# Raw weights in buffers of their own, earlier loads of W1 and of the first four graphs, and more products of ones ahead of the first graph

## The diff under test

The raw weights C1, C2, C3 and w get buffers of their own in place of the lanes' tmp; v_row shares w_row's buffer, the bias tiles b2 and c3 are loaded once and broadcast, the buffer `fourth` goes, and the four blocks of hidden activations share raw_W1 and raw_W2. W1 is the first load, W2 the fifth of the weights, and the graphs and x of lanes 0 to 3 are loaded ahead of most weights. The column sums of W2 and WT and the row of v move from lane 3's banks into those of lanes 0 and 1, behind the step Upre1 of that lane; the step X1 of lanes 0 and 1 waits for them in the first round. TensorE multiplies ones 24 times at the start, and seven times more behind lane 0's first K. The turns of all engines are written anew for the set-up and the first round, and remain as they were from there on.

```diff
-FIRST_PRODUCTS = 10
+FIRST_PRODUCTS = 24
+SECOND_PRODUCTS = 7
...
-ONCE_SP = """dW2, dbet, dgam, db1, da, dW1, dC1, dc1, db2, dC3, dw, dC2, dw0, dWT, dc3, dc2"""
-TURNS_SP = """w w a1 w a0 x0 x1 w w w w w w w w w w a2 x2 a3 x3 w w w H0 G0 H1 G1 H2 G2 t0 b0 a0 t1 b1 H3 G3 x0 o0 a1 t2
-    b2 H0 G0 x1 t3 o1 b3 a2 H1 G1 x2 t0 o2 b0 a3 H2 G2 x3 t1 o3 b1 a0 H3 G3 x0 t2 o0 b2 a1 H0 G0 x1 t3 o1 b3 a2
+ONCE_SP = """dW1, dgam, dbet, db1, dW2, db2, dc1, dC1, dC2, dc2, dc3, dC3, dWT, dw0, da, dw"""
+TURNS_SP = """w w a0 x0 a1 x1 w w w a2 x2 w a3 x3 w w w w w w w w w w H0 G0 H1 G1 H2 G2 H3 G3 t0 b0 t1 b1 a0 x0 a1 o0 t2
+    b2 x1 o1 H0 G0 t3 b3 a2 H1 G1 x2 t0 o2 b0 a3 H2 G2 x3 t1 o3 b1 a0 H3 G3 x0 t2 o0 b2 a1 H0 G0 x1 t3 o1 b3 a2
...
-TURNS_PE = """ww00000011 0w0221w101 0121002221 3210010020 0100312002 0011211230 0101011033 1130113220 0220011221
-    1122333020 1232302011 0011330223 3222330330 0112330031 3122112200 1330033300 1001122300 1102023322
+TURNS_PE = """001101000w 220w121233 10221w2001 1012022113 20w0302013 1010130031 1010210021 2131133002 0003312120
+    1121200220 0122333113 0011302000 2302332201 0103320103 3122112200 1330033300 1001122300 1102023322
...
-ONCE_SC = """W1h, C1h, C3h, C2h, WTh, wh"""
-TURNS_SC = """00000ww10w 11w2011002 23ww102231 0211331002 2200012000 3011210011 0031202111 0000303320 1122112301
+ONCE_SC = """W1h, C1h, C2h, C3h, WTh, wh"""
+TURNS_SC = """w001100101 1201223202 30w0w233w3 1121022102 w1w2003011 0012320110 0313011321 0000232101 1120000102
...
-ONCE_DV = """gh, wcol, bb, W1l, centre, W2h, b2half, W2l, cWT, wsub, va, vs, vrow, vsum, vc"""
-TURNS_DV = """w00ww0000w ww110ww020 02000111ww 1ww31ww3w2 2212011210 0101202220 2120113133 3102000001 0022203210
+ONCE_DV = """W1l, gh, b2half, wcol, centre, W2h, W2l, bb, wsub, va, cWT, vs, vrow, vsum, vc"""
+TURNS_DV = """0w011w0000 1111202w10 300w32222w 0w00w12w11 2w22112022 1w3w333100 020111w3w1 ww02223210 3331330000
...
-TURNS_GP = """0000w1110w w221123w00 220w333031 0101022011 2001021210 0001121203 3000121300 1132322133 1100122301
+TURNS_GP = """0001110122 201232w33w 33w0011022 10w012w120 0211013300 0132110020 3021131010 0020031223 1111130022
...
-        v_row = sb("v_row", [P, F])
+        v_row = w_row
...
-        b2_t = sb("b2_t", [P, T, F])
-        c3_t = sb("c3_t", [P, T, F])
+        b2_t = sb("b2_t", [P, F])
+        c3_t = sb("c3_t", [P, F])
...
-        fourth = sb("fourth", [P, TH, F])[:, :, :]
...
-        raw_C = [tmp[n][:, :, :] for n in range(3)]
-        raw_w = tmp[3][:, :, :]
+        raw_C = [sb(f"raw_C{n + 1}", [P, T, F])[:, :, :] for n in range(3)]
+        raw_w = sb("raw_w", [P, T, F])[:, :, :]
...
-        wa_scratch = hid[LANES - 1][:, 0:T, :]
-        h_turned = [v.rearrange("p a b -> p (a b)")[:, 0:FH] for v in (raw_W1, fourth, raw_W2, raw_WT)]
+        wa_scratch = raw_C[0]
+        h_turned = [v.rearrange("p a b -> p (a b)")[:, i * FH:(i + 1) * FH] for v in (raw_W1, raw_W2) for i in range(2)]
...
             def w2_sums():
+                pe.wait_ge(*after("Upre1", 0, Round(0)))
                 pe.wait_ge(halves_set, 1)
                 pe.wait_ge(loaded["W2"], 16)
...
-                        last = nc.tensor.matmul(ps[3][:, 0, 2 * m:2 * m + 2], raw_W2[:, k, m * P:(m + 1) * P],
+                        last = nc.tensor.matmul(ps[0][:, 1, 2 * m:2 * m + 2], raw_W2[:, k, m * P:(m + 1) * P],
...
             def wt_sums():
-                pe.wait_ge(centred, 1)
-                pe.wait_ge(bb_set, 1)
+                pe.wait_ge(*after("Upre1", 1, Round(0)))
...
-                    if q == 3:
-                        pe.wait_ge(centred, 1)
-                        pe.wait_ge(bb_set, 1)
-                        pe.wait_ge(wt_centred, 1)
-                        pe.wait_ge(v_laid, 1)
                 product(banks(q), (HT[q],), BH[q], T, N + 2, passes=((0, 0),), stop=False).then_inc(pe_done[q], 1)
+
+            def work_on_ones(times):
+                for _ in range(times):
+                    nc.tensor.matmul(ps[3][:, 0, 0:P], ones[:, :], ones[:, :], start=True, stop=True)
 
             def k_end(q, it):
                 pe.wait_ge(*after("BHl", q, it))
                 product(banks(q), (HT[q],), BH[q], T, N + 2, passes=((0, 1),), start=False).then_inc(pe_done[q], 1)
+                if it.first and q == 0:
+                    work_on_ones(SECOND_PRODUCTS)
...
             pe.wait_ge(ones_set, 1)
-            for _ in range(FIRST_PRODUCTS):
-                nc.tensor.matmul(ps[3][:, 0, 0:P], ones[:, :], ones[:, :], start=True, stop=True)
+            work_on_ones(FIRST_PRODUCTS)
...
                 if it.first:
                     pool.wait_ge(b2_halved, 1)
-                    pool.wait_ge(low_set[f"C{q + 1}" if q < 3 else "w"], 1)
-                    if q == 3:
-                        pool.wait_ge(wa_set, 1)
```

More of the change, by code:

```diff
@@ L274, in graph_layers @@
         h_parts = [[v[:, :, P:2 * P].rearrange("p k (a b) -> p k a b", a=S) for v in big[q]] for q in range(LANES)]
-        h_crossed = [v.rearrange("p a b -> p (a b)")[:, FH:2 * FH] for v in (raw_W1, fourth, raw_W2, raw_WT)]
+        h_crossed = h_turned
         h_home = [h_crossed[q].rearrange("p (a k b) -> p k a b", a=S, b=B) for q in range(LANES)]
@@ L326, in load_w @@
                 sp.dma_start(raw_w[P - 1:P, 1, :], w[P:P + 1, :]).then_inc(loaded["w"], 16)
[L328 to L332, removed]
             def store(q, it):
@@ L361, in _ @@
                 "dW2": load("W2", raw_W2, tiles(W2T, TH)), "dgam": load("gam", gam[:, :], gamma),
-                "dbet": load("bet", bet[:, :], beta), "db2": load_twice("b2", b2_t, over_rows(b2, F)),
+                "dbet": load("bet", bet[:, :], beta), "db2": load("b2", b2_t[:, :], over_rows(b2, F)),
                 "dC1": load("C1", raw_C[0], tiles(C1, T)), "dc1": load("c1", c1_t[:, :], c1),
                 "dC2": load("C2", raw_C[1], tiles(C2, T)), "dc2": load("c2", c2_t[:, :], c2),
-                "dC3": load("C3", raw_C[2], tiles(C3, T)), "dc3": load_twice("c3", c3_t, over_rows(c3, F)),
+                "dC3": load("C3", raw_C[2], tiles(C3, T)), "dc3": load("c3", c3_t[:, :], over_rows(c3, F)),
                 "dWT": load("WT", raw_WT, tiles(WT, 2 * T)), "dw": load_w, "dw0": load("w_row", w_row[:, :], over_rows(w[P, :], F)),
@@ L402, in start @@
                     weights_split(it, *weights)
+                    if name == "X1" and it.first and q in (0, 1):
+                        for bank_read in ((centred, bb_set) if q == 0 else (wt_centred, v_laid)):
+                            pe.wait_ge(bank_read, 1)
                     for step in first_waits:
@@ L425, in w2_rows @@
                     for t in range(T):
-                        last = nc.tensor.transpose(ps[3][:, s, t * P:(t + 1) * P],
+                        last = nc.tensor.transpose(ps[0][:, 1, s * F + t * P:s * F + (t + 1) * P],
                                                    w2_columns[:, s, t:t + 1].to_broadcast([P, P]), ident[:, :])
@@ L430, in wt_sums @@
             def wt_sums():
-                pe.wait_ge(centred, 1)
-                pe.wait_ge(bb_set, 1)
+                pe.wait_ge(*after("Upre1", 1, Round(0)))
                 pe.wait_ge(loaded["WT"], 16)
                 for k in range(T):
-                    last = nc.tensor.matmul(ps[3][:, 0, 0:F], ones[:, :], raw_WT[:, k, :], start=(k == 0),
+                    last = nc.tensor.matmul(ps[1][:, 1, F:2 * F], ones[:, :], raw_WT[:, k, :], start=(k == 0),
                                             stop=(k == T - 1))
@@ L440, in v_transpose @@
                 pe.wait_ge(const_set, 2)
-                pe.wait_ge(centred, 1)
-                pe.wait_ge(bb_set, 1)
+                pe.wait_ge(wt_centred, 1)
                 pe.wait_ge(v_summed, 1)
                 for t in range(T):
-                    last = nc.tensor.transpose(bank[3][1][:, 0, t * P:(t + 1) * P],
+                    last = nc.tensor.transpose(bank[1][1][:, 0, t * P:(t + 1) * P],
                                                vcol[:, t:t + 1].to_broadcast([P, P]), ident[:, :])
@@ L784, in halve_b2 @@
             def halve_b2():
-                dve.wait_ge(loaded["b2"], 16 * T)
-                nc.vector.tensor_scalar(b2_t[:, :, :], b2_t[:, :, :], 0.5, None, ALU.mult).then_inc(b2_halved, 1)
+                dve.wait_ge(loaded["b2"], 16)
+                nc.vector.tensor_scalar(b2_t[:, :], b2_t[:, :], 0.5, None, ALU.mult).then_inc(b2_halved, 1)
             def w1_low():
@@ L800, in w2_sums_away @@
                 dve.wait_ge(w2_summed, 1)
-                summed = ps[3][:, 0, 0:2 * T].rearrange("p (t s) -> p t s", s=2)
+                summed = ps[0][:, 1, 0:2 * T].rearrange("p (t s) -> p t s", s=2)
                 nc.vector.tensor_scalar(w2_columns[:, 0, :], summed[:, :, 0], -1.0 / FH, None, ALU.mult)
@@ L806, in beta_w2 @@
                 dve.wait_ge(w2_turned, 1)
-                nc.vector.tensor_copy(bb_t[:, :], ps[3][:, 1, 0:F]).then_inc(bb_set, 1)
```

(26 more changed lines are left out.)

## What the kernel has to compute

```python
def layer(x, f): return layernorm(x + f(x))            # no gain, no bias
# adj: [256, 256], about 6% of it and the diagonal set; w0 = adj[0, :]
# 1 hypergraph: H = adj != 0, Dn = 1 / (H @ w0), Be = 1 / H.sum(0)
conv(x, W, b) = Dn * (H @ (Be * (H.T @ (x @ W.T)))) + b
f1(x) = conv(LN(relu(conv(x, W1, b1))) * gamma + beta, W2, b2) + x    # 256 -> 512 -> 256
# 2 graph convolution, three times
f2(x) = adj @ (relu(adj @ (relu(adj @ (x @ C1) + c1) @ C2) + c2) @ C3) + c3
# 3 mean of neighbours
f3(x) = relu(concat(x, (adj @ x) / deg) @ WT)
# 4 attention on one score per node
y = x @ w; s = y @ a; A = leaky(8 * tanh((s_i + s_j) / 8)); A = exp(A) * adj
f4(x) = (A / A.sum(-1) * adj.sum(-1)) @ x @ w
```

## The kernel as it stood

| what | value |
|---|---|
| median of 3 runs | 890.04 us (887.67 to 893.32) |
| profiled execution, its own time | 892.4 us |
| its span | 890.0 us |
| mean granted TensorE clock | 0.987 |
| TensorE busy | 860.2 us (97%) |
| VectorE busy | 739.1 us (83%) |
| ScalarE busy | 678.8 us (76%) |
| GpSimd busy | 656.3 us (74%) |

### One profiled run, no edit

The page is one execution under the profiler, slowest core; times in us unless marked ns, Lnnn a source line. Parts: engine busy times, 40 slices in busy tenths (PEclk is TensorE's granted clock), DMA queues, the critical chain, the costliest instruction groups (busy, mean ns, idle before and its releaser), DMA issues.

```text
span 890.0 us, 18561 instructions
## 1 busy us (share of the span) xinstructions
PE 860.2 (97%) x6638; PEld 828.5 (93%) x6638; DVE 739.1 (83%) x2263; ACT 678.8 (76%) x1351; POOL 656.3 (74%) x758
## 2 busy tenths in 40 slices
PE   6999999999999999999999999999999999989985
PEld 5889999999999999999999999999999999988985
DVE  4867888888889988888988888898888889867597
ACT  4656778778887778788787878878778887666775
POOL 4866767777887767887777788777778877676865
PEclk7899999999999999999999999999999999999999
DMA  7210222121222211122221112222111223211111
GB/s 210 86 36 25 83 72 84 63 69 52 69 84 84 85 60 63 46 84 84 84 83 61 62 47 83 84 84 84 60 59 50 85 84 96 71 36 60 49 49 47
DMA packets 73213, 63.58 MB, mean 71 GB/s; under 512 B 4386, under 2 KB 64546, under 8 KB 73122
## 3 DMA queue, kind: packets, MB, share of 16 engines
q1 hardware_dynamic: 73122, 62.41, 21.5%
HBM read 37.23 MB, written 25.17 MB: 70 GB/s over the span
## 4 chain that ended last, share of the span: by engine, by line
PE 77%; DVE 7%; ACT 5%; DMA 5%; POOL 3%; issue 2%; SPq 0%; ACTq 0%; DVEq 0%; POOLq 0%
PE ps L390 59%; PE ps L512 8%; PE ps L578 4%; PE ps L587 4%; DMA raw_WT<-h_blocks 1%; PE ps L521 1%; DMA raw_W<-in_W1T_dram 1%; ACT cur L658 1%; DMA hid<-blocks 1%; DVE stats L937 1%; DMA h_blocks<-raw_WT 1%; POOL op_low L1117 1%; PE ps L619 1%; ACT op_high L720 1%; POOL big_low L1117 1%
## 5 line engine op out<-in xcount | busy, mean ns | idle before, releaser
L1117 POOL TENSOR_TENSOR rows_low<-cur,rows_high 128x512 fp32r<-128x512 f32 x128 | 154.1, 1204 | 66.0 <-ACT rows_high L675 58.7
L1198 POOL TENSOR_TENSOR small<-small,minus_half 128x2 f32<-128x2 f32 x160 | 111.1, 695 | 75.5 <-DVE small L946 73.9
L720 ACT ACTIVATE op_high<-ps 128x512 fp32r<-128x512 f32 x160 | 94.8, 593 | 92.8 <-PE ps L587 61.6
L1117 POOL TENSOR_TENSOR op_low<-hid,op_high 128x512 fp32r<-128x512 f32 x96 | 123.6, 1293 | 16.0 <-ACT op_high L682 14.6
L908 DVE TENSOR_TENSOR op_low<-ps,op_high 128x512 fp32r<-128x512 f32 x160 | 106.6, 668 | 21.5 <-ACT op_high L720 21.1
L658 ACT ACTIVATE cur<-tmp,small 128x256 f32<-128x256 f32 x128 | 69.9, 594 | 12.1 <-DVE small L955 12.0
L730 ACT ACTIVATE hid<-ps,c_t 128x256 f32<-128x256 f32 x128 | 53.5, 470 | 24.9 <-PE ps L390 24.7
L937 DVE BATCH_NORM_STATS2 stats<-tmp 128x6 f32<-128x256 f32 x192 | 71.1, 413 | 0.2
L682 ACT ACTIVATE op_high<-hid 128x512 fp32r<-128x512 f32 x96 | 60.6, 633 | 11.5 <-DVE hid L980 9.8
L1117 POOL TENSOR_TENSOR big_low<-hid,big_high 128x512 fp32r<-128x512 f32 x32 | 41.3, 1290 | 33.5 <-ACT big_high L698 33.4
L675 ACT ACTIVATE rows_high<-cur 128x512 fp32r<-128x512 f32 x96 | 61.7, 643 | 1.9
(11 more groups left out here) (193 smaller groups left out, 3103.2 us busy)
## 6 DMA issues: line engine op xcount, KB each, us to landing
adj<-in_adjT_dram SPq DMA_DIRECT2D x32, 256.0 KB, 3.1
cur<-in_x_dram SPq DMA_DIRECT2D x32, 256.0 KB, 3.1
blocks<-hid SPq DMA_DIRECT2D x32, 256.0 KB, 2.1
hid<-blocks SPq DMA_DIRECT2D x32, 256.0 KB, 2.8
out_dram<-hid SPq DMA_DIRECT2D x32, 256.0 KB, 2.4
h_blocks<-raw_W SPq DMA_DIRECT2D x16, 256.0 KB, 2.0
raw_W<-h_blocks SPq DMA_DIRECT2D x16, 256.0 KB, 2.8
h_blocks<-fourth SPq DMA_DIRECT2D x8, 256.0 KB, 2.1
```

The costliest lines, as they stand in the source:

```text
L720: nc.scalar.activation(op[q][0][:, :, :], bank[q][0], ACT.Copy).then_inc(sc_done[q], 1)
L1117: return nc.gpsimd.tensor_tensor(dst, whole, f32(high), ALU.subtract)
L1198: nc.gpsimd.tensor_tensor(col(q, RS), mv(q)[:, :, 1], minus_half[:, :], ALU.pow)\
```

## Forecast, written ahead of the run

TensorE was taken to set the time, with only the first 36 us open to change; -2.8 - 2 - 3.5 + 2 + 1.5 + 0.5 = -4.3 us gave 886 us, range 881 to 891 us.

## Timing with the edit

Change in run time: -0.76%.

The changed kernel takes 884.09 us (median of 8 runs, 881.93 to 886.18), the kernel before 890.78 us (median of its 8 runs in the same session, 887.50 to 893.32). The ratio is 0.9924, with a 95% interval of 0.9906 to 0.9942: 6.7 us faster, by less than 1%.

The account below looks back on a forecast made before the run.

Parts of the forecast that it names:

- Where the time is won: Whole run: only the 36 us before TensorE becomes continuous can change; what is won there shifts the end by as much.
- The waits for W1 and behind the set-up work on VectorE: First 36 us: TensorE idles 1.9 us ahead of the first Z and 2.8 us inside the first U.
- the wait inside the first U: Hidden layer, set-up: W1 loaded first, its low part first on VectorE, gives back 2.8 us.
- the second graph's K in the gaps: TensorE, set-up: the second K fills some 2 us of the other waits.
- the 0.5 us that VectorE was to keep: VectorE's own set-up work, gapless from 30 to 36 us, keeps part of the gain: +0.5 us.
- the clock's recovery: TensorE, set-up: if the ones hold the clock, half of the 7 us lost at half clock returns, 3.5 us.
- the 14 products of ones added at the start: TensorE, start: they take 6.5 us, of which waits hide about 4.5, so +2 us.
- the seven behind the first K: TensorE, set-up: seven more ones cost up to 3.2 us, a good part falling into the wait for K: +1.5 us.
- The strongest way to the other side: Set-up: slow ones, first K 3 us late, seven add 3 us, clock still drops; about 892 us, no chance given.

## Looking back

### Why the prediction was right in its number and wrong in one of its reasons

**What the cause is.** The gain comes from the new order of loads and turns taken together. Without any added product of ones it brings 5.4 us, where the whole change brings 6.7; the 1.3 us between them are within the noise. The changed kernel takes 884.09 us against 890.78 us (ratio 0.9924, 0.9906 to 0.9942). With the new order but only the ten old products of ones it takes 884.47 us (0.9939, 0.9916 to 0.9962), which cannot be told from that. With the new turns and the old loads it takes 892.67 us (1.0035), with the old turns and the new loads 896.06 us (1.0072), with the new buffers alone 891.10 us (1.0016), and with the ones alone 889.54 us (0.9999). So neither half of the order pays without the other, and neither the ones nor the buffers pay alone. In the changed kernel the gain takes the form of a higher clock: in the first 36 us TensorE was busy with real products for 21.5 us before and 21.4 us after, and got through 101 instructions of them before and 138 after.

**Where the time is won: right.** The prediction said that only the first 36 us matter, since TensorE is busy for 743.6 of the 750 us from 100 to 850 us, and that what is won there shifts the end. The K step (the first of each graph) of the third graph moved from 32.21 to 23.72 us, that of the eighth graph was 4.9 us early, that of the 31st 4.3 us, and the span ended 5.7 us early. Between the 31st and the last graph it gained another 2.1 us, because in the profiled run of the kernel before the clock fell once more near 788 us; that lies far behind the set-up, and the prediction had no such term.

**The waits for W1 and behind the set-up work on VectorE: right.** The prediction took -2.8 us for the wait inside the first U (the hidden layer, which multiplies by W1) and -2 us for the second graph's K in the gaps. Both happened: that wait of 2.8 us is gone, since VectorE takes W1's low part at 6.1 instead of 15.2 us and the low part of Z ahead of W2's centring, and the wait of 1.9 us ahead of the first Z (the step behind K) is filled. The new order also moves W2's sums behind the first U, and the third graph is there in time: VectorE waited 0.9 us for it before, and not at all after. In the new order with ten ones the third graph's K starts at 21.56 us instead of 32.21 and the eighth graph's 8.1 us earlier; in the time it is worth 5.4 us (0.61% of the 889.43 us of the kernel before in that session), 3.4 to 7.5 us by the interval. The prediction's terms for the order, -4.3 us with the 0.5 us that VectorE was to keep, lie inside that interval. But the 5.4 us hold what the clock gives back in the new order as well; no run separates the two.

**The clock: this step failed.** The prediction let the clock's recovery hang on the ones and gave them 3.5 us, half of what the half clock cost. The ones do raise the rate. In the old order with 24 and seven ones the granted clock from 9 to 36 us was 0.87 instead of 0.68, and the products of Z ran at 0.40 us for a pair of 256 columns each instead of 0.63. Yet the third graph's K started at 32.10 us, 0.1 us from its place, and the eighth graph's 1.9 us late, because TensorE then waited 3.3 us for VectorE's hidden rows, ahead of which VectorE itself idled 2.8 us for the load of the third graph, and 1.3 us for WT's load; the ratio was 0.9999 (0.9985 to 1.0012). A faster engine does not help where the loads set the pace. In the changed kernel the 24 ones at the start did not hold the clock either: the first K's second part, at 10.98 us, and the seven ones behind it ran at the half rate, and the full one returned at 14.65 us. And in the new order the clock comes back without added ones. With ten ones the first two K ran at the half rate up to 13.7 us (four products of 258 columns in 1.06 us, against 0.64 later), and everything behind them at the full one, TensorE having been busy from 10.7 us on with gaps of 0.2 us at most. The Trainium skill ("TensorE: Matmul & The Clock Gate", What's actually happening) says that the throttled state is the default and that activity releases it. By that rule the trace agrees: of the 48 instructions of ones at the start of the changed kernel, 14 were done in the first 3.0 us and the other 34 in 4.2 us.

**The price of the ones: too high for the 14, about as forecast for the seven in the trace, not visible in the time.** The prediction counted +2 us for the 14 products of ones added at the start, taking 6.5 us for them, and +1.5 us for the seven behind the first K. The 14 took 2.6 us and cost next to nothing: the first K starts at 9.05 us with them and at 8.97 us without, because their second half runs fast and the wait for the graph covers them. The seven take 3.0 us of TensorE on the chain of waits; without them the third graph's K starts 1.3 us earlier, and with neither group 2.2 us; the 0.9 us between these two go with the second graph's load, which reached VectorE at 8.81 us in the one trace and at 7.92 us in the other. The times, 882.59 us without the seven (0.9920, 0.9900 to 0.9941) and 884.47 us without both, leave open whether the end gains anything. By my estimate from the two intervals, all ones together may still be worth up to 4 us in the new order, or cost 1 us.

**The sum.** That -4.3 us came within 2.4 us of the 6.7 us is in part luck: the 3.5 us credited to the ones for the clock and the 3.5 us charged for them cancel in the sum, and neither was seen in the time. What is left is the order, -2.8 - 2 + 0.5, and what it brought holds a recovery of the clock that the prediction had booked to the ones. The strongest way to the other side, the clock falling at the next wait after a late first K, did not come about: the first graph's K was 0.4 us early. The danger lay elsewhere: new loads under the old turns cost 7.9 us on the first K, and new turns under the old loads 7.4 us.

**What stays open.** Without both groups of ones the trace leads the changed kernel by 3.2 us at graph 8, by 1.7 us at graph 31 (777.37 against 779.05 us) and is level at graph 32 (799.54 and 799.18 us). The last step is a fall of the clock from 782 to 785 us that the changed kernel does not have; whether the ones have any part in that, or chance, was not tried. Of the loads, W1's place was seen to cost the wait (10.8 us of ScalarE when it comes late); that of the third graph was seen to cost VectorE 2.8 us where it comes late and TensorE is quick; its early place was not tried by itself. Nor was the new order in the old buffers tried, so that the buffers are needed for it is argued from the waits in the code, not shown.

### What to carry to other kernels

Where engines take their work in a fixed order, the loads and the turns are one schedule: put the loads in the order in which the first turns ask for them, and measure the two together, since each alone made this kernel slower. Before paying for a higher clock, see what ends TensorE's waits in that stretch; if other engines or loads do, faster products only lengthen the waits. Filling the waits with real products may bring the clock back by itself: here it did, with the first two K still at the half clock. Products that nothing reads are free only where the next real product would wait anyway: those ahead of the first graph were, those behind the first K stood on the path in the trace.

### What the hardware showed that was not expected

- The granted clock in the records can miss a slow stretch. With ten ones in the new order it reads 1.00 from 9 to 21 us, while four products of 258 columns took 1.06 us at 11.77 and 12.63 us and 0.64 us at 22.13 us; in the kernel before, the 1.06 us go with a recorded 0.50. The same holds for the first ones: 4.6 us for 20 instructions at a recorded 1.00 in the kernel before. The Trainium skill ("TensorE: Matmul & The Clock Gate", Seeing it yourself) warns that the trace's clock events have been seen to be unreliable; this run agrees. The step from one product to the next is the better reading.
- A late load that an early turn asks for passes nearly its whole delay on to everything behind it in that engine's queue, also to work that does not need it: with W1's turn 8.2 us late on ScalarE (12.81 against 4.59 us) TensorE's first K came 7.8 us late, although its graph had reached VectorE by 6.9 us.
